# Taking the plain maxima of two heads with one VectorE instruction, in a fused four-layer kernel on eight cores

### Which function is being tuned?

```python
# layer 0 (RMS norms, rotary positions); layers 1 and 2 are alike
h = modulate(rmsnorm(x, norm1_w), sh_msa, sc_msa)
q, k, v = ...                                   # 16 heads, head dimension 8
attn = jnp.einsum('bnhd,bmhd->bhnm', q, k) * scale
attn = jax.nn.softmax(attn, axis=-1)            # needs the maximum over the 512 keys of each query and head
o = jnp.einsum('bhnm,bmhd->bnhd', attn, v).reshape(B, N, C)
x = x + g_msa * (o @ proj_w.T + proj_b)
x = x + g_mlp * ff                              # the MLP
# layer 3
x = x + gate_msa * ssm_out
x = x + gate_mlp * ff_out
return x
```

### Which lines change?

The three `smax` banks become one PSUM tensor of 128 x 3 x 512. `PAIRS` finds maxima whose numbers are 3n and 3n + 1 in the order of all maxima, and which belong to the same set of job 0 or job 8. Their matmuls write banks 0 and 1, the lower column first; VectorE skips the first of the two and at the second reduces both banks in one instruction, which writes two columns of `nmax` and frees both banks. TensorE waits for a bank until the pair that held it is taken. All other maxima are taken as before. The tables that make the order are new throughout. In the diff "..." stands for lines left out.

```diff
 CHAIN_AT = {
-    2: [137, 142, 144, 152, 154, 160, 160, 169, 177, 181, 184, 187, 307, 217],
...
+    2: [141, 144, 147, 152, 154, 159, 161, 172, 175, 181, 185, 188, 370, 215],
...
-TICK_AT = [54, 93, 133, 174, 228, 242, 282, 309, 549]
+TICK_AT = [55, 94, 134, 175, 266, 280, 320, 347, 590]
 MAX_AT = [
-    [30, 30, 35, 38, 40, 31, 36, 41, 44, 53, 46, 51, 61, 63, 66, 57],
...
-    [495, 515, 471, 537, 549, 541, 539, 540, 544, 553, 550, 552, 561, 554, 557, 559],
+    [33, 31, 35, 38, 38, 33, 35, 41, 44, 55, 53, 54, 58, 67, 61, 62],
+    [53, 74, 59, 63, 75, 70, 70, 73, 79, 64, 87, 67, 78, 80, 81, 94],
...
+    [545, 536, 532, 577, 590, 585, 579, 581, 584, 595, 593, 594, 602, 599, 603, 598],
 ]
...
-FOLD_LAG = [7, 6, 9, 1, 46, 27, 2, 7, 0, 4, 170]
+FOLD_LAG = [7, 7, 7, 1, 45, 26, 3, 4, 2, 3, 161]
...
 LAY_AT = {
-    1: [-162, -17, -59, -81],
+    1: [-152, 16, 18, -72],
 }
...
 HEAT = {
-    ('rope', 0): 8, ('hT', 3, 1, 0): 2, ('qk_rows', 0): 10, ('mods', 3): 6, ('norm', 8, 3, 0): 13, ('max', 8, 11): 4,
...
+    ('rope', 0): 7, ('hT', 3, 1, 0): 3, ('qk_rows', 0): 10, ('mods', 3): 8, ('norm', 8, 3, 0): 14, ('max', 8, 11): 5,
...
+def max_column(j, h):
+    return R * set_halves(j, set_of(j, h)).index(h // PLACES) + h % R
+
+
+def in_pair(i):
+
+    a, b = i - i % MAX_BANKS, i - i % MAX_BANKS + 1
+    of = list(MAXES)
+    if i % MAX_BANKS > 1 or b >= len(of):
+        return ()
+    (j, h), (k, g) = of[a], of[b]
+    if j != k or set_of(j, h) != set_of(j, g) or j not in FOURS:
+        return ()
+    return tuple(sorted((a, b), key=lambda n: max_column(*of[n])))
+
+
+PAIRS = [in_pair(i) for i in range(len(MAXES))]
+
+
+def bank_taken(i):
+
+    u = next(u for u in range(i - 1, -1, -1) if max_bank(u) == max_bank(i))
+    return max(PAIRS[u]) + 1 if PAIRS[u] else u + 1
+
+
+def max_bank(i):
+    return PAIRS[i].index(i) if PAIRS[i] else i % MAX_BANKS
...
-        smax = [ctx.enter_context(nc.psum_tensor(f"smax{i}", [128, N], f32)) for i in range(MAX_BANKS)]
+        smax_all = ctx.enter_context(nc.psum_tensor("smax", [128, MAX_BANKS, N], f32))
+        smax = [smax_all[:, i, :] for i in range(MAX_BANKS)]
...
-                    c = R * set_halves(j, k).index(h // PLACES) + h % R
+                    c = max_column(j, h)
...
-                    else:
+                    elif not PAIRS[i]:
                         nc.vector.tensor_reduce(found, smax[i % MAX_BANKS][:, 0:w], AX.X, ALU.max, negate=True).then_inc(smax_free, 1)
+                    elif i == max(PAIRS[i]):
+                        a, b = (max_column(*list(MAXES)[u]) for u in PAIRS[i])
+                        nc.vector.tensor_reduce(nmax[:, n % NMAX_SLOTS, a:b + 1:b - a], smax_all[:, 0:2, 0:w], AX.X, ALU.max,
+                                                negate=True).then_inc(smax_free, 2)
...
                     if i >= MAX_BANKS:
-                        pe.wait_ge(smax_free, i - MAX_BANKS + 1)
+                        pe.wait_ge(smax_free, bank_taken(i))
...
-                    mm(smax[i % MAX_BANKS][:, 0:n], qx[l % 2][rows_, h % PLACES, q_slice(j)], kx[l % 2][rows_, k_place(l, h), 0:n],
+                    mm(smax[max_bank(i)][:, 0:n], qx[l % 2][rows_, h % PLACES, q_slice(j)], kx[l % 2][rows_, k_place(l, h), 0:n],
                        start=True, stop=True).then_inc(smax_full, 1)
```

More of the change, by code:

```diff
@@ L190 @@
 O_COPIES = {(j, p): n for n, (j, p) in enumerate((j, p) for j in range(len(JOBS)) for p in range(len(o_parts(j))))}
-FOLD_LAG = [7, 6, 9, 1, 46, 27, 2, 7, 0, 4, 170]
+FOLD_LAG = [7, 7, 7, 1, 45, 26, 3, 4, 2, 3, 161]
 REP_AT = {
[L195 to L200, removed]
+    2: [191, 193, 191, 191, 201, 197, 201, 205],
+    3: [267, 271, 280, 271],
+    4: [295, 295, 314, 314],
+    5: [413],
+    6: [510],
+    7: [517, 514, 552],
 }
 LAY_AT = {
-    1: [-162, -17, -59, -81],
+    1: [-152, 16, 18, -72],
 }
@@ L208 @@
 REP_START = {
-    ('k', 0): 28, ('q', 0): 29, ('k', 1): 27, ('k', 2): 29, ('k', 3): 34, ('q', 1): 40, ('k', 4): 31, ('k', 5): 37,
+    ('k', 0): 24, ('q', 0): 24, ('k', 1): 22, ('k', 2): 27, ('k', 3): 33, ('q', 1): 39, ('k', 4): 41, ('k', 5): 34,
     ('k', 6): 37, ('k', 7): 42,
@@ L223 @@
+    ('max', 8, 4): 4, ('fold', 3, 0): 4, ('hT', 1, 0, 0): 6, ('oT', 8): 5, ('max', 7, 12): 5, ('mid', 1, 0): 9,
+    ('norm', 2, 1, 0): 4, ('norm', 8, 2, 1): 4, ('mid', 5, 2): 3, ('mid', 6, 2): 7, ('max', 5, 3): 6, ('out', 3, 0): 4,
+    ('up', 6, 1, 0): 1, ('norm', 2, 0, 1): 1, ('down', 7, 1): 2, ('split', 5, 2): 3, ('max', 0, 13): 2, ('max', 5, 15): 5,
+    ('out', 7, 1): 5, ('split', 1, 0): 2, ('max', 4, 0): 4, ('down', 8, 3): 2, ('max_rows', 5, 1): 1,
 }
 START_AT = [
-    (('condition',), 0), (('stats', 0), 0), (('stats', 1), 0), (('norm', 0, 0, 0), 0), (('hT', 0, 0, 0), 2),
@@ L227 @@
[L227 to L235, removed]
+    (('condition',), 0), (('stats', 0), 0), (('stats', 1), 0), (('norm', 0, 0, 0), 0), (('hT', 0, 0, 0), 0),
@@ new lines @@
+    (('norm', 1, 0, 0), 0), (('turns',), 1), (('angles',), 1), (('modcol',), 0), (('hT', 1, 0, 0), 0), (('build', 'k', 0), 2),
+    (('qk_rows', 0), 0), (('qk_weight', 0), 4), (('sines',), 2), (('build', 'k', 1), 8), (('qk_rows', 1), 3),
+    (('gates', 0), 10), (('qk_sum', 0), 7), (('rope', 0), 10), (('build', 'k', 2), 13), (('qk_weight', 1), 10),
+    (('qk_sum', 1), 10), (('mods', 0), 5), (('mods', 1), 7), (('rope', 1), 10), (('qk_rms',), 11), (('build', 'q', 0), 13),
+    (('gates', 1), 19), (('build', 'q', 1), 7), (('build', 'q', 2), 0), (('edge',), 4), (('qk_unit', 0), 18),
@@ L236 @@
+    (('turn', 1), 13), (('qk_unit', 1), 18), (('split', 0, 0), 19), (('gate', 0), 29), (('split', 1, 0), 20),
+    (('mods', 2), 17), (('mid', 0, 0), 20), (('mods', 3), 18), (('mid', 1, 0), 20), (('gate', 1), 29), (('evacuate',), 27),
+    (('v', 0, 0), 56), (('exp_table',), 12), (('zeros', 1), 3), (('gated', 0), 69), (('bias', 0, 0, 0), 98),
+    (('bias', 1, 0, 0), 79), (('gated', 1), 110), (('gated', 2), 129), (('gated', 3), 195),
 ]
```

### What does the profiler show before the change?

The page is one execution under the profiler, slowest core; times in us unless marked ns, Lnnn a source line. Parts: engine busy times, 40 slices in busy tenths (PEclk is TensorE's granted clock), DMA queues, the critical chain, the costliest instruction groups (busy, mean ns, idle before and its releaser), DMA issues.

```text
span 207.0 us, 6179 instructions; the slowest of 8 cores (204.9 to 207.0 us)
## 1 busy us (share of the span) xinstructions
PE 189.2 (91%) x2327; PEld 126.2 (61%) x2327; DVE 145.5 (70%) x459; ACT 140.7 (68%) x285; POOL 48.3 (23%) x107
## 2 busy tenths in 40 slices
PE   7799899999999899999989999999996979999754
PEld 5589445566666566667657667656755865345633
DVE  4669589999988797467788898985363569822341
ACT  5579877777887756856637677679987552896231
POOL 6755006860000602001013240250341200000110
PEclk9889999999999999999999999999999999999996
DMA  4997149000000000000000000000000000000000
GB/s 74 271 284 237 44 75 228 6 3 4 4 1 4 3 1 3 4 3 0 3 0 2 5 4 2 3 6 0 4 3 0 0 0 3 2 3 2 3 0 13
DMA packets 6299, 6.77 MB, mean 33 GB/s; under 512 B 937, under 2 KB 5246, under 8 KB 6270
## 3 DMA queue, kind: packets, MB, share of 16 engines
q1 hardware_dynamic: 6270, 6.38, 11.8%
HBM read 5.67 MB, written 0.07 MB: 28 GB/s over the span
## 4 chain that ended last, share of the span: by engine, by line
PE 52%; issue 18%; ACT 11%; DVE 9%; POOL 4%; DMA 3%; SPq 0%; POOLq 0%; DVEq 0%; ACTq 0%
PE spare L1649 9%; PE o_acc L1518 8%; PE smax L1447 8%; PE st L1491 4%; ACT L900 3%; PE spare L1700 2%; PE spare L1661 2%; PE st L1383 2%; PE spare L1608 2%; PE spare L1569 2%; DMA small<-in_small 2%; POOL rstd L854 2%; PE st L1486 2%; ACT probs L915 1%; POOL wdown L832 1%
## 5 line engine op out<-in xcount | busy, mean ns | idle before, releaser
L915 ACT ACTIVATE probs<-st 128x512 f32<-128x512 f32 x120 | 64.9, 593 | 12.5 <-PE st L1491 10.4
L1210 DVE TENSOR_REDUCE nmax<-smax 128x1 f32<-128x512 f32 x80 | 50.6, 683 | 5.5 <-PE smax L1447 5.3
L1447 PE MATMUL smax<-kx,qx 64*128 64x512 bf16 (+3 forms) x144 | 37.7, 347 | 1.6 <-ACT kx L985 0.8
L1518 PE MATMUL o_acc<-probs,vx 128*9 128x128 f32 x864 | 33.9, 274 | 0.0
L1207 DVE CUSTOM_DVE_ANT_0 seen<-smax,causal 128x128 f32<-128x128 f32 (+3 forms) x64 | 28.8, 487 | 2.5 <-PE smax L1447 1.8
L1491 PE MATMUL st<-qx,kx 64*128 64x128 bf16 x416 | 29.2, 217 | 0.3
L1491 PEld LDWEIGHTS st<-qx,kx 64*128 64x128 bf16 x416 | 19.8, 94 | 6.9 <-issue 1.7
L1518 PEld LDWEIGHTS o_acc<-probs,vx 128*9 128x9 f32 x864 | 17.9, 89 | 8.5 <-issue 3.3
L854 POOL TENSOR_TENSOR rstd<-ve,minus_half 128x2 f32<-128x2 f32 (+1 forms) x12 | 7.6, 633 | 57.6 <-DVE ve L1121 33.9
L1447 PEld LDWEIGHTS smax<-kx,qx 64*128 64x128 bf16 x144 | 10.3, 93 | 17.4 <-issue 8.9
L1383 PE MATMUL smax<-warm 128*128 128x256 bf16 x106 | 17.2, 313 | 1.1 <-POOL warm L761 1.1
(11 more groups left out here) (200 smaller groups left out, 301.9 us busy)
## 6 DMA issues: line engine op xcount, KB each, us to landing
wada<-in_wada SPq DMA_DIRECT2D x3, 384.0 KB, 8.3
row<-in_row_vecs SPq DMA_DIRECT2D x1, 896.0 KB, 10.3
qx<-parts SPq DMA_DIRECT2D x12, 48.0 KB
wup<-in_wup SPq DMA_DIRECT2D x2, 256.0 KB, 5.8
wdown<-in_wdown SPq DMA_DIRECT2D x2, 256.0 KB, 6.9
wqkv<-in_wqkv SPq DMA_DIRECT2D x2, 192.0 KB, 6.5
wup<-in_wup SPq DMA_DIRECT2D x1, 341.0 KB
x<-in_x SPq DMA_DIRECT2D x2, 128.0 KB, 2.3
```

The lines of the kernel that those rows point to most:

```text
L915: nc.scalar.activation(probs[:, v % PROB_SLOTS, :], st[v % ST_BANKS][:, :], ACT.Exp, scale=SCALE).then_inc(exp_done, 1)
L1210: nc.vector.tensor_reduce(found, smax[i % MAX_BANKS][:, 0:w], AX.X, ALU.max, negate=True).then_inc(smax_free, 1)
L1447: mm(smax[i % MAX_BANKS][:, 0:n], qx[l % 2][rows_, h % PLACES, q_slice(j)], kx[l % 2][rows_, k_place(l, h), 0:n], start=True, stop=True).t ...
L1518: last = mm(o_bank(j, p)[VW * r:VW * r + HD + 1, 128 * g:128 * g + 128], vx[l % 2][:, H * kt + R * g + r, :], probs[:, v % PROB_SLOTS, 128 ...
```

### How long did it take before?

| | before |
|---|---|
| device time, median of 3 | 209.43 us (209.12 to 209.71) |
| the profiled execution: its own time | 208.7 us |
| the profiled execution: span of the slowest core | 207.0 us |
| spans of the eight cores | 204.9 to 207.0 us |
| mean granted TensorE clock of the cores | 0.983 to 0.995 |
| PE busy | 189.2 us (91%) |
| DVE (VectorE) busy | 145.5 us (70%) |
| ACT (ScalarE) busy | 140.7 us (68%) |
| POOL (GpSimd) busy | 48.3 us (23%) |
| chain that ended last | PE 52%, issue 18%, ACT 11%, DVE 9% |

### Did it help?

Change in run time: +0.74%.

The kernel after took 210.94 us at the median against 209.23 us before, measured again beside it: a ratio of 1.0074, with a 95% interval of 1.0047 to 1.0102. It is slower. Measured again later, beside other runs, it was slower again: 1.0043 (1.0013 to 1.0072).

The account below looks back on a forecast made before the run. In the last job VectorE's maxima set the pace at first, then attention steps run through ScalarE's exponentials. From 209.4 us, minus 0.2 for pairs and 0.4 for the new order, it forecast 208.8 us, between 207.2 and 210.5.

Parts of the forecast that it names:

- 0.2 from the pairs: First and last jobs: six paired maxima save 0.4 us, half or more lost to holding banks, so 0.2 us gained.
- 0.4 from the new order of the work: Whole plan: new places of chains, maxima and idle matmuls; local swaps may close some waits, taken as 0.4 us gained.
- 136 where there had been 124: Whole plan: the counts of idle matmuls sum to 136 instead of 124, included in the new order's 0.4 us gain.
- The pair's own price: VectorE's maxima: 512 further elements add about 0.53 us, a second instruction 0.60, so each pair saves 0.07 us.
- The strongest way to slower: Last job: two of three banks bound, TensorE stalls 0.6 us at each of five pairs; 210.4 us; slower overall 0.28.
- half or more of the gain goes to that: At the pairs: waiting for the second matmul and freeing the first bank late takes half or more of 0.4 us.

### Why was the prediction wrong?

The prediction said 208.8 us, a gain of 0.6: 0.2 from the pairs and 0.4 from the new order of the work, with a range up to 210.5. Measured were 210.94 us against 209.23, a ratio of 1.0074 (1.0047 to 1.0102); in a second measurement it was 1.0043 (1.0013 to 1.0072).

**Main cause: TensorE's clock on some of the eight cores.** Idle matmuls are matmuls on a constant tile whose result nobody uses. The new table has none of them behind the norm, the split and the attention output's transpose of the last layer-1 chain (14 before), nor behind the last fold of the last job (3 before). On a core at full clock TensorE was busy 2.12 us of the 3 between 161 and 164 us, where it had been 2.76, and 2.20 us of the 4 between 187 and 191 us, where it had been 2.51. Behind these stretches, at about 169 and 193 us, the granted clock fell to 1.2 GHz for about 3.4 us on one or two of the eight profiled cores, not on the others, and the time is that of the slowest core. In the profile it took 208.2 us with both drops. A core with the second alone took 206.7 us, and cores at full clock from 14 to 200 us took 205.1 to 205.9 us, or 206.9 us where the clock had been low at 6 to 12 us. In four executions it was another core each time (2, 0, 1, 6), with 208.2 to 209.9 us.

The cause is shown from both sides. Those 17 idle matmuls added to the kernel after gave 0.9970 of before (0.9946 to 0.9993), with no drop between 14 and 198 us; the same 17 taken out of the kernel before, without any pairs, gave 1.0041 (1.0005 to 1.0077), with a drop at 165 us on one profiled core and at 192 us on another. With 14 added and not the 3, only the second drop was left in the profile, and the ratio was 1.0017 (0.9987 to 1.0048). A core with a mean granted clock of 0.975 or less, as two drops gave in the profiles, is in 12 of 14 executions of the kernel after. It is in 5 of 9 of the kernel before without the 17, and in none of 42 of the kernel before or of 9 of the kernel after with the 17 put back.

**The step that failed: the idle matmuls were summed, not placed.** The prediction counted 136 where there had been 124 and took them as part of the order, with no price of their own. There were more in all, but fewer where the chain is thin. It also never named the clock as a way to slower. And the 0.4 us that it took for the new order as a whole had no row behind it. The new order alone, with every maximum taken singly, was 1.0024 of before (1.0001 to 1.0047): a loss of about 0.5 us where a gain of 0.4 was forecast.

**It reasoned on one core.** On core 7, at full clock from 14 to 200 us in both kernels, about half of the 0.6 us forecast was there: its last down projection started at 201.88 us instead of 202.19, 0.21 of it from the order and 0.10 from the pairs. That is one core of one execution each, and the other cores at full clock differ among themselves by more (201.6 to 202.4 us after). The fastest core of an execution was not faster: 205.3 us on average, against 204.8 before. The metric takes the worst of eight, so a drop that strikes one core in eight sets the time of most executions.

**The pair's own price was right.** The prediction had 0.07 us saved per pair. Five pairs saved 0.35 us in the last job (24.12 us against 24.47 with every maximum taken alone in the same order). A reduction of 1024 elements took 1223 ns, one of 512 took 683. The Trainium skill (VectorE: DVE Perf Modes, "The TRN2 errata") has (N + 151) / 0.96 ns for an fp32 `tensor_tensor` add. Taken for this reduction, it gives 1224 ns for 1024 elements and 691 for 512, as estimates from that page, and the trace agrees within 1.2%. In the first job the one pair saved nothing: from the first maximum to the first layer's down projection core 7 took 49.84 us with it and 49.62 without. So 0.10 us of the 0.35 was left at the last down projection, half of the 0.2 us that the prediction took for all pairs.

**The banks cost what was feared, but only in the old order.** The strongest way to slower, TensorE and VectorE waiting for one another at the pairs, does not outweigh what the pairs save in the new order. With the pairs in the order of before it does: 1.0117 of before (1.0059 to 1.0174), with 1.0 us lost in the last job alone and every core slower, even those at full clock. The prediction's "half or more of the gain goes to that" was too small for that order. In the new order the same stage, from the last job's first maximum to the down projection of layer 2, took 24.47 us without pairs, 0.83 more than the 23.64 before, and the pairs took 0.35 of that back. Between 75 and 160 us the kernel after gained 0.88 us. So on a core at full clock the order gained in the middle and spent most of it at the end.

**Still open.** The new order without pairs was 1.0024 of before (1.0001 to 1.0047), where the kernel after had 1.0074 (1.0047 to 1.0102) and 1.0043 (1.0013 to 1.0072). The intervals meet, so whether the pairs make a drop of the clock likelier was not settled. With the pairs in the old order two cores had a drop at about 195 us although all idle matmuls were in place, so these are not the only thing that decides. Nor is the first measurement's larger loss explained.

Two more things were not settled. With the 17 put back the kernel is faster than before, though its fastest core is not (205.4 us on average against 204.8): its slowest core is (206.3 against 207.2). In the profile before, two of the three longest cores had a drop at 8 to 13 us, and with the 17 put back no core had one ahead of 198 us. That is one profile of each, and the kernel after had such an early drop on one core. And the low clock at the end takes more with the new order: no core in 39 executions with it had a mean granted clock over 0.992, where 66 of the 336 cores in 42 executions of the kernel before had 0.995 or more. The new table also lacks six idle matmuls behind `ssm_out`, a step at about 198 us. No run put them back, so it is not shown that they are the reason.

### What carries over to other kernels?

When a plan is made anew, compare where TensorE's idle matmuls stand, stretch by stretch, not how many there are; those that mattered here stood in chains of small dependent steps. Read the granted clock of every core, not of one: if one core in eight is long at a lower clock and the rest are as before, the work is not slower and the clock is. An instruction over two buffers out of three saved 0.07 us each time here, but it waits for the second buffer and frees the first late: in the order that was not made for it, it cost 1.0 us in the last job.

### What was not expected of the hardware?

Cores that had run the same instructions at the same times to within 0.1 us parted: at about 169 us core 2 fell to 1.2 GHz and core 3 kept 2.4 GHz, though TensorE had been busy 2.12 of the 3 us from 161 us on both. No gap of TensorE was longer than 0.8 us in the 10 us ahead of that fall. The Trainium skill (TensorE: Matmul & The Clock Gate, "A second HAM failure mode: psum-queue depth-cycling") tells of a kernel in which frequent short idle times between groups of matmuls make the clock move between its two levels; the trace agrees that no long gap is needed. The same page says, in "The HAM clock gate", that the monitor does not start with the kernel, so that the point of change varies; that would fit one core falling and its neighbour not, and no run here shows the monitor's phase.

The first drop had cost core 2 1.12 us against core 3 by the last maximum of the last job (181.57 and 180.45 us), and both 2.6 us by the last down projection (204.69 and 202.09 us).
